# Graph-attention kernel: first pass and edge pass with position marks, weights in PSUM, other load and store order

### What does this kernel compute?

```python
# x = x + GAT(layernorm(x))
xh = (x @ W).reshape(N, H, D)
a_src = jnp.einsum('nhd,hd->nh', xh, att_src)
a_dst = jnp.einsum('nhd,hd->nh', xh, att_dst)
e = jax.nn.leaky_relu(a_src[src] + a_dst[dst], 0.2)
m = jax.ops.segment_max(e, dst, num_segments=N)
e = jnp.exp(e - m[dst])
denom = jax.ops.segment_sum(e, dst, num_segments=N)
msg = xh[src] * (e / denom[dst])[:, :, None]
out = jax.ops.segment_sum(msg, dst, num_segments=N).reshape(N, H * D) + bias
# then: batch norm over nodes, residual; 8-expert top-2 FFN; segment sum of
# layernormed rows over the edges, projected; slice attention
```

### What was edited?

The marks compare a lane number kept in PSUM with the place in the tile of the last edge of the same destination (`seat_e`, made once by a scan in the first phase), instead of destinations broadcast from DRAM with destinations. The weights are also written to PSUM and the messages read them there. The masks are turned ahead of the logits; the gathers take their indices from `src_e` directly. Two batches are gathered in `spread_phase` instead of one. The other loads of the first phase wait for the edges; the node tables are stored per body. Gathers into 125 rows become gathers into 128 rows. Many hardware loops (Fori) become Python loops, and the residual is no longer stored and reloaded around the experts.

```diff
 # first_phase, SyncE
+            sp.wait_ge(edges_f, 1)
+            sp.dma_start(k.dst_pad..., dstq[:, :]).then_inc(pad_out, 16)
             sp.wait_ge(zeroed, 1)
+            sp.wait_ge(x_in, 16)
             for h in range(H):
                 sp.dma_start(k.adst_edge..., zeros[:, :]).then_inc(cleared, 16)
+            for i in range(NT // TB):
+                sp.wait_ge(taken, (i + 2) * TB)
+                sp.dma_start(adst_rows[:, i * TB:(i + 1) * TB, :], k.xh[:, i * TB:(i + 1) * TB, XW:RW]).then_inc(out_done, 16)
 # first_phase, ScalarE
+            act.wait_ge(edges_in, 64)
             act.dma_start(w[:, :, 0:C], k.a["L0_gnn_W"]...)
...
+            for i in range(NT // TB):
...
+                if i:
+                    store(i - 1)
+            store(NT // TB - 1)
-            act.wait_ge(taken, NT + TB)
-            act.dma_start(k.xh_tab..., k.xh[:, :, 0:XW]).then_inc(out_done, 16)
-            act.dma_start(k.adst_tab..., k.xh[:, :, XW:RW]).then_inc(out_done, 16)
 # first_phase, VectorE
+            me(dve, v.scalar_tensor_tensor(out=seat0[:, :], in0=same[:, 1:J * EP + 1], scalar=-1.0, in1=minus[:, :], op0=ALU.add, op1=ALU.mult))
+            me(dve, v.tensor_tensor_scan(seat[:, ::-1], same[:, 1:J * EP + 1][:, ::-1], seat0[:, ::-1], 0.0, ALU.mult, ALU.add))
-            with dve.Fori(0, NT) as t:
-                v.tensor_scalar(tile_of(trash, t)[:, 0:EP], tile_of(window, t), k.node[:, bass.ds(t, 1)], None,
-                                ALU.is_lt, ALU.add, accum_out=before[:, bass.ds(t, 1)])
+            for t in range(NT):
+                v.tensor_scalar(trash[:, t, 0:EP], window[:, t, :], k.node[:, t:t + 1], None, ALU.is_lt, ALU.add, accum_out=before[:, t:t + 1])
 # spread_phase, GpSimd (HERE = 2)
-            for t in range(SB):
-                pool.indirect_dma_start(out=k.slots[0][0][:, t, :], ...)
+            for b in range(HERE):
+                for t in range(SB):
+                    pool.indirect_dma_start(out=k.slots[b][0][:, t, :], ...)
 # edge_phase
-                sp.dma_start(dstb[s][:, :], dst_rows[bass.ds(b, 1), :].to_broadcast([EP, SB * EP])).then_inc(dstb_in[s], 16)
-                nc.gpsimd.tensor_copy(ix[s][:, :], k.src_e[:, bass.ds(b * SB, SB)]).then_inc(ix_made, 1)
+            for b in range(HERE, NB):
+                if b >= R:
+                    pool.wait_ge(sums, b * SB + SB)
                 for t in range(SB):
-                    ...in_offset=bass.IndirectOffsetOnAxis(ap=ix[s][:, t:t + 1], axis=0)
+                    ...in_offset=bass.IndirectOffsetOnAxis(ap=k.src_e[:, b * SB + t:b * SB + t + 1], axis=0)
-                    v.tensor_tensor(same[s % 2], dstb[s % 2], k.dst_e[...] broadcast, ALU.is_equal)
+                    v.tensor_tensor(same[s % 2], lane (PSUM) broadcast, k.seat_e[...] broadcast, ALU.is_equal)
-                        v.tensor_tensor(f, f, rows[s][:, t0:t1, C:C + H]... broadcast, ALU.mult)
+                        v.tensor_tensor(f, f, weight[:, t0 * H:t1 * H] (PSUM)... broadcast, ALU.mult)
+                    nc.scalar.activation(weight, shifted[:, :, :]..., ACT.Exp).then_inc(weights_made, 1)
 # into 128 rows instead of 125: window, mains, chain, ys and their indices
-        ys = sb("ys", [P, 2, NT, C])
+        picked = sb("ys", [128, 2, NT, C])
+        ys = picked[0:P, :, :, :]
 # the residual stays in SBUF
-            sp.dma_start(k.x1_tab.rearrange("(t p) c -> p t c", p=P), k.res[:, :, :]).then_inc(xn_out, 16)
-            sp.dma_start(k.res[:, :, :], k.x1_tab.rearrange("(t p) c -> p t c", p=P)).then_inc(x1_in, 16)
-            dve.wait_ge(x1_in, 16)
 # norm_stats and others
-    with dve.Fori(0, NT) as t:
-        v.bn_stats(k.stats[:, bass.ds(t, 1), :]..., tile_of(k.res, t))
+    for t in range(NT):
+        v.bn_stats(k.stats[:, t, :], k.res[:, t, :])
```

More of the change, by code:

```diff
@@ L112, in setup @@
     k.ones = k.sb("ones", [128, 128])
+    k.lane = k.sb("lane", [128, EP])
     k.res = k.sb("res", [P, NT, C])
@@ L229, in _, with store @@
             act.sem_inc(xt_made, TB)
-            with act.Fori(0, NT // TB) as i:
+            xh_rows = k.xh_tab.rearrange("(t p) c -> p t c", p=P)
+            def store(i):
+                act.wait_ge(taken, (i + 2) * TB)
+                act.dma_start(xh_rows[:, i * TB:(i + 1) * TB, :], k.xh[:, i * TB:(i + 1) * TB, 0:XW]).then_inc(out_done, 16)
+            for i in range(NT // TB):
                 for s in range(TB):
@@ L244, in _ @@
             nc.gpsimd.memset(zeros[:, :], 0.0).then_inc(zeroed, 1)
+            nc.gpsimd.iota(minus[:, :], pattern=[[0, J], [-1, EP]], base=0, channel_multiplier=0, allow_small_or_imprecise_dtypes=True).then_inc(placed, 1)
             nc.gpsimd.memset(k.ones[:, :], 1.0)
+            nc.gpsimd.iota(k.lane[:, :], pattern=[[1, EP]], base=0, channel_multiplier=0, allow_small_or_imprecise_dtypes=True)
+            for rows in (tiles_i[:, :], k.main_rows[:, :], k.chain_rows[:, :], k.places[:, :, :]):
+                nc.gpsimd.memset(rows, 0)
             me(pool, nc.gpsimd.memset(k.ident[:, :], 0.0))
@@ L260, in _ @@
             pe.wait_ge(consts, 1)
-            for b, t in enumerate((dstq, srcq, same, same)):
+            for b, t in enumerate((dstq, srcq, same, same, seat)):
                 for j in range(J):
@@ L272, in _ @@
             pe.wait_ge(banks_read, 1)
-            with pe.Fori(0, NT // TB) as i:
+            for i in range(NT // TB):
                 for s in range(TB):
@@ L351, in _ @@
             norm_body(0)
-            with dve.Fori(0, NT // TB - 1) as i:
-                me.loop(i, TB)
+            for i in range(NT // TB - 1):
                 norm_body(i + 1)
                 take_body(i)
-                me.end(NT // TB - 1)
             take_body(NT // TB - 1)
             dve.wait_ge(windows_in, 16 * NT)
-            with dve.Fori(0, NT) as t:
-                v.tensor_scalar(tile_of(trash, t)[:, 0:EP], tile_of(window, t), k.node[:, bass.ds(t, 1)], None,
-                                ALU.is_lt, ALU.add, accum_out=before[:, bass.ds(t, 1)])
+            for t in range(NT):
+                v.tensor_scalar(trash[:, t, 0:EP], window[:, t, :], k.node[:, t:t + 1], None, ALU.is_lt, ALU.add, accum_out=before[:, t:t + 1])
             me(dve, v.memset(mark[:, :], 0.0))
@@ L393, in norm_stats @@
     v = k.nc.vector
-    with dve.Fori(0, NT) as t:
-        v.bn_stats(k.stats[:, bass.ds(t, 1), :].rearrange("p a s -> p (a s)"),
-                   tile_of(k.res, t))
+    for t in range(NT):
+        v.bn_stats(k.stats[:, t, :], k.res[:, t, :])
     norm_factors(k, dve, deviations, roots)
@@ L481, with edge_phase @@
 R = 4
+HERE = 2
 def rows_slots(k, name, width, slots, ctx):
     return [(k.sb(f"{name}_rows{s}", [EP, SB, width], F32, ctx), k.gather_sem(f"{name}_rows_in{s}")) for s in slots]
-def edge_phase(k, name, table, weighted, here):
+def edge_phase(k):
     nc, st = k.nc, k.steps
     ctx = ExitStack()
-    sums_w = C + H if weighted else C
-    out_w = RW if weighted else C
+    sums_w = C + H
     BK = 7
@@ L500, in edge_phase @@
     with ctx:
[L501 to L504, removed]
+        sb = lambda n, s, d=F32: k.sb(f"gat_{n}", s, d, ctx)
+        sem = lambda n: k.sem(f"gat_{n}")
         same = [sb(f"same{s}", [EP, SB, EP]) for s in range(2)]
[L506 to L516, removed]
+        outs = [sb(f"outs{s}", [EP, SB, RW]) for s in range(2)]
+        logit0, logit, shifted = (sb(n, [EP, SB, H]) for n in ("logit0", "logit", "shifted"))
+        mask8 = sb("mask8", [EP, 2, SB, H])
+        masks = sb("masks", [SB * H, 2 * EP])
+        maxima = sb("maxima", [SB * H, EP])
+        outs_free, lanes, outs_out = sem("outs_free"), sem("lanes"), [sem(f"outs_out{s}") for s in range(2)]
+        same_made, mask_made, masks_turned, masks_in = sem("same_made"), sem("mask_made"), sem("masks_turned"), sem("masks_in")
+        logits_made, logits_turned = sem("logits_made"), sem("logits_turned")
         maxima_made, maxima_turned, maxima_in, less_max = sem("maxima_made"), sem("maxima_turned"), sem("maxima_in"), sem("less_max")
@@ L519, in edge_phase @@
         block = ctx.enter_context(nc.Block())
+        turned_logit, turned_mask = k.ps[0][0:SB * H, 0:EP], k.ps[0][0:SB * H, 0:2 * EP]
+        running, weight = k.ps[0][0:SB * H, EP:2 * EP], k.ps[0][:, EP:EP + SB * H]
+        turned_max, lane = k.ps[0][:, 2 * EP:2 * EP + SB * H], k.ps[0][:, 3 * EP:4 * EP]
         @block.sync
         def _(sp):
-            out_rows = k.parts[0:ET * EP, 0:out_w].rearrange("(b t e) c -> e b t c", t=SB, e=EP)
-            dst_rows = k.dst_pad.rearrange("(b e) -> b e", b=NB)
+            out_rows = k.parts[0:ET * EP, :].rearrange("(b t e) c -> b e t c", t=SB, e=EP)
@@ L525, in _ @@
             sp.sem_inc(outs_free, 2)
-            def load(b, s, guarded=True):
-                if guarded:
-                    sp.wait_ge(same_made, b)
-                sp.dma_start(dstb[s][:, :], dst_rows[bass.ds(b, 1), :].to_broadcast([EP, SB * EP])).then_inc(dstb_in[s], 16)
```

(135 more changed lines are left out.)

190 lines of the change are left out of this document (67 added, 123 removed).

### What does the profiler show before the change?

One profiled execution on the slowest core, in us unless ns is written; L12 is line 12 of the kernel. 1 busy time (PEld: TensorE's weight loads), 2 busy tenths in 40 slices (PEclk: granted clock), 3 DMA queues, 4 the chain that ended last, 5 costly groups with the idle time before them and its releaser, 6 DMA issues. The chain is left out here.

```text
span 2574.7 us, 30295 instructions
## 1 busy us (share of the span) xinstructions
PE 1408.0 (55%) x6534; PEld 1142.1 (44%) x6535; DVE 1049.7 (41%) x2083; ACT 460.2 (18%) x1262; POOL 1246.6 (48%) x1282
## 2 busy tenths in 40 slices
PE   0503444444443113567997899601655565657877
PEld 0303333333332012457997799501443444445556
DVE  4604333333333177733334444542232333346543
ACT  0103323323332001123444333100000000002210
POOL 1357777777774670002330333363777777711320
PEclk8756666767666556557999899755787777769988
DMA  2125666666665400232224333452333333310001
GB/s 98 56 44 167 213 222 221 225 219 222 222 224 170 127 19 13 78 106 84 72 71 128 113 107 108 115 119 93 104 106 104 106 104 106 104 29 1 0 0 50
DMA packets 190807, 287.65 MB, mean 112 GB/s; under 512 B 38599, under 2 KB 153346, under 8 KB 190664
## 3 DMA queue, kind: packets, MB, share of 16 engines
q0 software_dynamic: 58736, 134.19, 18.6%
q1 hardware_dynamic: 122076, 145.80, 17.3%
q10 hardware_dynamic: 9950, 7.12, 1.0%
HBM read 199.04 MB, written 87.82 MB: 111 GB/s over the span
## 5 line engine op out<-in xcount | busy, mean ns | idle before, releaser
L558 POOL DMA_INDIRECT gat_rows<-xh_tab,gat_ix x378 | 439.6, 1163 | 133.3 <-issue 111.9
L792 PE MATMUL bank<-sum_rows,sum_hot 128*125 x896 | 294.2, 493 | 317.1 <-SPq L766 274.0
L775 POOL DMA_INDIRECT sum_rows<-xn_tab,src_e x392 | 370.6, 945 | 168.4 <-issue 116.0
L792 PEld LDWEIGHTS bank<-sum_rows,sum_hot 128*125 128x125 f32 x896 | 212.6, 248 | 398.8 <-issue 357.5
L626 PE MATMUL bank<-gat_rows,gat_same 128*128 128x264 f32 x784 | 238.2, 475 | 87.4 <-DVE gat_rows L599 87.4
L626 PEld LDWEIGHTS bank<-gat_rows,gat_same 128*128 128x128 f32 x784 | 186.0, 242 | 135.4 <-issue 94.7
L813 DVE TENSOR_TENSOR sums<-sums,bank 125x256 f32 x224 | 94.0, 421 | 349.1 <-PE bank L792 338.9
L1440 POOL COPY e_ix<-slot_token 128x1 int32 x112 | 20.4, 183 | 379.2 <-PEq L1489 218.7
L646 ACT COPY gat_outs<-bank 128x264 f32<-128x264 f32 x392 | 148.3, 378 | 163.0 <-PE bank L626 145.6
L1635 DVE TENSOR_TENSOR e_h<-e_gated,bank 128x342 f32<-128x342 f32 (+1 forms) x112 | 57.1, 510 | 235.2 <-ACT e_gated L1585 235.2
L1443 POOL DMA_INDIRECT e_x<-xn_tab,e_ix x112 | 108.9, 972 | 88.4 <-POOL e_ix L1440 87.6
(11 more groups left out here) (422 smaller groups left out, 2936.0 us busy)
## 6 DMA issues: line engine op xcount, KB each, us to landing
parts<-gat_outs SPq DMA_DIRECT2D x28, 1904.0 KB, 8.1
gat_dstb<-dst_pad SPq DMA_DIRECT2D x28, 896.0 KB, 5.5
y_tab<-e_y SPq DMA_DIRECT2D x112, 128.0 KB, 2.5
w_raw<-in_L_ffn_w_dram SPq DMA_DIRECT2D x32, 256.0 KB
e_y<-y_tab SPq DMA_DIRECT2D x56, 128.0 KB, 2.0
sum_rows<-xn_tab,src_e POOLq DMA_INDIRECT x392, 2.7
gat_rows<-xh_tab,gat_ix POOLq DMA_INDIRECT x378, 3.9
xh_tab<-xh ACTq DMA_DIRECT2D x1, 3222.7 KB
```

Source lines behind the costliest of these rows:

```text
L558: pool.indirect_dma_start(out=rows[s][:, t, :], out_offset=None, in_=table, in_offset=bass.IndirectOffsetOnAxis(ap=ix[s][:, t:t + 1], axis ...
L775: pool.indirect_dma_start(out=rows[:, at // IP % (RING * GPAIRS), at % IP, :], out_offset=None, in_=k.xn_tab, in_offset=bass.IndirectOffse ...
L792: m = nc.tensor.matmul(k.ps[s][0:P, 0:C], hot[u][:, s, c, :], rows[:, bass.ds(slot, 1), c, :].rearrange("p a c -> p (a c)"), start=(c == 0 ...
```

### What were the times without the change?

| quantity | before |
| --- | --- |
| time, median of 3 runs | 2573.34 us |
| profiled execution, its own time | 2576.65 us |
| its span | 2574.7 us |
| busy PE / DVE / ACT / POOL | 1408.0 / 1049.7 / 460.2 / 1246.6 us |
| granted TensorE clock, mean | 0.737 |
| 300 to 500 us: busy PE / DVE / ACT / POOL | 92.8 / 72.5 / 61.7 / 153.9 us |
| 300 to 500 us: share of the DMA engines, rate | 0.67, 221 GB/s |
| store of a batch of sums, issue to landing | 8.1 us |

### Did it help?

Faster: a run takes 5.4% less time than it did.

In four runs beside the kernel before on the same chip, the changed kernel took 2432.39 us (2431.57 to 2433.14) and the kernel before 2571.39 us (2569.34 to 2575.88). The ratio is 0.9457, with a 95% interval of 0.9441 to 0.9473: 139 us less. The forecast was 2415 us.

A forecast was written before the change was run, and what follows sets the result against it. GpSimd's issue of 378 gathers was taken to set the edge pass's pace. Savings of 92 (edge pass), 37 (first phase), 19 (combination and chain rows) and 10 (other loops) sum to 158 us: 2415 us, range 2388 to 2445.

The forecast's parts named there:

- the extra 0.2 us: Edge pass: each gather's extra 0.2 us over the sum pass's comes from marks and messages, all operands in SBUF, holding GpSimd up.
- The rival: Edge pass: DMA traffic, not VectorE, holds the gathers, so 1163 ns stays; about 2590 us; chance of slower 0.02.
- The edge-pass term: Edge pass: a batch costs GpSimd 17.8 us instead of 21.2; 3.4 x 27 batches = 92 us less.
- the 0.3 us per batch allowed for other VectorE work: Edge pass: a batch at 17.5 us of GpSimd becomes 17.8 with what other VectorE work still stretches.
- nothing else takes over: Edge pass: other engines need about 14 us per batch and the DMA queues lose the broadcast loads, so none becomes limiting.
- The second prefetched batch: Spread: prefetching a second batch only moves its 17.5 us of issue there from the edge pass.
- The step that failed: First phase, 37 us: edges at 8 us instead of 28.24 (20 less, 3 back for seats), loop gaps 9.5, small table 11.
- The smaller terms: Outside edge pass and first phase: combination 13 us, chain rows 6, other unrolled loops 10.
- The combination: Combination: 50 gathers into 128 rows instead of 125 save 0.25 us each, and the reload goes: 13 us.
- The 10 us for other loops without gaps: Other loops of the kernel: unrolling them gives 10 us.
- The 6 us for the chain rows of the node phase: Chain rows: 25 gathers into 128 rows instead of 125 save 0.25 us each where waited for: 6 us.

### Why was the prediction right in kind and 17 us off?

**The main cause of the measured outcome** is that GpSimd issues the edge pass's gathers faster, because VectorE's long instructions no longer read two operands from SBUF while it does. The forecast took the extra 0.2 us that each gather needed over those of the sum pass to be this, and the runs show it. In the kernel before a gather took 1163 ns in the mean, in the changed one 948. With the messages' weights put back in SBUF and nothing else, the gathers took 1081 ns and the kernel 54 us more; with the marks' lane numbers put back too, 1147 ns and 77 us more. These costs are counted from a second measurement of the changed kernel, in which it took 148 us less than the kernel before; counted from the first, 139 us less, they are 46 and 69 us. The gathers' busy time grew by 49 and 73 us. Either way the place of two operands is half of the gain. The rest, by the traces, is mainly 25 us in the first phase, 23 in the index copies and idle time around the gathers, 11 in the combination and 10 in other loops. In the traces a gather beside such an instruction takes 1.6 to 2.8 us to issue, and 0.95 beside the same instruction with one operand in PSUM. VectorE itself gained nothing: a message instruction took 2025 ns before and 2017 after, the marks 2023 and 2018. The Trainium skill, page "SBUF — State Buffer", section "SBUF: two separate sides", says that VectorE and GpSimd share a pair of ports under an exclusive lock, taken for a whole instruction, and that a VectorE operation with two SBUF inputs takes it against a GpSimd operation that reads SBUF. The traces agree for the issue of a gather: with the messages' operands both in SBUF, two gathers begun beside two messages were each done 0.8 to 0.9 us after the message that they began beside had ended. The same section says that GpSimd can't write the descriptors of a DMA while VectorE runs in a mode that uses two ports; here two SBUF inputs had that effect. In these traces a gather is held for what is left of the instruction that it begins beside, and the longest, 2.8 us, is one whole instruction of 2.0 us and the 0.8. So a batch's messages, 4.0 us of VectorE, cost GpSimd 1.9 us, and its marks, 2.0 us, cost 0.9.

**The rival** was that DMA traffic stretched the gathers, so that 1163 ns would stay and the time rise to 2590 us. With the 28 broadcast loads put back, and the rate up from 219 to 275 GB/s, the gathers took 946 ns and the kernel 4 us more, within the noise. The rival is out.

**The edge-pass term** was 92 us; the stage gave 102. It set 17.8 us of GpSimd per batch against 21.2, 3.4 less in 27 batches. Measured in the edge pass as busy time, idle time and index copies, it is (439.6 + 133.3 + 5.5) / 27 = 21.4 us before and (345.2 + 116.2 - 5.6 at the phase's start) / 26 = 17.5 after, 3.9 less. Two small things were off: the 21.2 left out the 5.5 us of the index copies themselves, and the 0.3 us per batch allowed for other VectorE work beside the gathers did not come, since 14 gathers at 0.95 us with 0.30 between them are the 17.5. That nothing else takes over held: at 948 ns per gather GpSimd still waits for TensorE's sums for only 2.7 us in the whole pass. The second prefetched batch was neutral, as said: the spread with it grew by 17.9 us (68.7 to 86.6), what a batch costs in the edge pass.

**The step that failed** is in the first phase, sized at 37 us: it gave 25. The forecast said that the edges, alone in the queues, would be there at 8 us, a figure with no measurement behind it. They came at 20.19, after 28.24 before. Their loads were of 97 partitions, and the profile shows what these ran at:

```profile
4.00:8.00 4.00, 0.00 (x0) 0.00 (x0) 0.00 (x0) 0.00 (x0) 0.20 (x2) 1.00 0.06 25
8.00:12.00 4.00, 0.00 (x0) 0.00 (x0) 0.00 (x0) 0.00 (x0) 0.00 (x0) 1.00 0.07 24
...
24.00:50.00 26.00, 5.97 (x24) 4.39 (x24) 23.35 (x68) 0.00 (x0) 2.38 (x2) 0.69 0.34 117
```

These are windows of the changed kernel; the last two numbers of a row are the share of the 16 DMA engines and GB/s. While only the edges load, the share is 0.06 to 0.07, one engine of 16, and 25 GB/s; while the nodes load, in rows of 125 partitions, it is 0.34, 5 of 16, and 117 GB/s. The two arrays' 397 KB at 25 GB/s are 16 us. So the loads were slow by their shape, not by their company, and putting them first could take away only the company. Split into 96 rows and one, they were done at 5.6 us, and the kernel took 12 us less (the first phase 14 by the traces), what the term lacked. The Trainium skill, page "DMA: Bandwidth & Descriptors", section "Why a DMA increments its semaphore by 16 and not by 1", says that a DMA uses the largest number of engines up to 16 that divides the number of rows on both sides; 97 gives 1, 125 gives 5 and 96 gives 16, and the trace agrees. The other parts of this term came as forecast: the counts follow each other at 0.27 us without the 0.24 us gaps, and the 12.7 us between VectorE's end and the first scatter became 1.4 (11 forecast). The forecast had read these 12.7 us as the 25.91 us issue of the small table. That issue ended at 132.42 us, before VectorE was done; what the phase still waited for was a transfer, the table's own behind the large one by the order of the kernel: from 140 us to the first scatter at 147.62 no compute engine works, and the DMA engines move 7 GB/s. The remedy was right, its reason not quite.

**The smaller terms.** The combination was to give 13 us and gave 11.4. The gathers into 128 rows take 967 ns instead of 1233, and the last group of rows is there 14.7 us sooner after the phase's start. But from there to the first gather of the sum pass 49.6 us pass, 46.4 before: the store of the normed rows, whose issue takes 21.6 us instead of 18.4, took 3 us back. Why it does is open. Storing and reloading the residual again made the kernel 3 us slower, within the noise. The 10 us for other loops without gaps are there, 4.4 in the router and 5.4 at the end. The 6 us for the chain rows of the node phase are not. The 25 gathers are issued in 949 instead of 1201 ns, 6.3 us less, yet the rows are there 41.9 us after the phase's start, 41.0 before. The DMA summaries of that stretch show the limit move, first the kernel before, then the changed one (packets, MB, share of 16 engines, where 5 engines of 16 would be 31.25%; then the median us from a gather's issue to its landing):

```profile
q0 software_dynamic: 3200, 3.43, 31.2%
...
gn_chain<-chains,chain_row POOLq DMA_INDIRECT x25, 3.9
```

```profile
q0 software_dynamic: 1200, 3.48, 90.2%
...
gn_chain<-chains,chain_row POOLq DMA_INDIRECT x25, 8.2
```

The same bytes in fewer packets now keep the DMA engines busy for 90% of the stretch, at the same rate, and a gather lands 8.2 us after its issue, not 3.9. The issue of the last gather ends at 775.9 us and the rows are used at 786.1, so the engines that move the rows, not GpSimd, set this end. Why they take so long there was not tried. And the experts, forecast unchanged, took 6.5 us more. Before the first gather of rows the weights take 60.7 us in the changed kernel and 54.9 before. They do so with the residual's table back as well (60.7), so its absence is not the reason; what is, stays open.

Together: 158 us were forecast, and the two profiled spans differ by 143.6. 12 us missing in the first phase, 6.5 in the experts and 3.6 in the chain and node phases (2.4 of the 6), 1.6 in the combination and 0.7 in the sum pass, against 10 more from the edge pass, are that difference. That the total came within 17 us is in part luck: 24 us of misses are partly covered by the 10 that the edge pass gave beyond its forecast. The remaining 3 us lie between single profiled runs and medians, and since the same kernel took 9 us less on another chip (2423.17), the part of the 17 us that is a chip's own can't be told.

### What carries over to other kernels?

When GpSimd's indirect DMAs set the pace, look at what VectorE runs beside the long ones: if it reads two operands from SBUF, a copy of the small, broadcast one in PSUM gave some 70 to 77 us here, at no cost in VectorE's own time. Before sizing a load as "alone in the queues", read the share of the DMA engines in a window where it runs: a row count such as 97 left 15 of 16 idle, and two loads of 96 and 1 rows were 14 us faster than one. And take the whole sequence of an engine for the time per batch, copies and the idle time in front of them included, not its largest group.

### What did the runs show that was not expected?

- A gather into 125 rows takes longer to issue than one into 128: 1233, 1244 and 1201 ns in three groups before, 967 ns and 949 ns for the first and last of these after, the last of them with VectorE nearly idle beside it. It isn't that more rows are always quicker: in both kernels four gathers into 98 rows, of 8 values each, took 968 and 963 ns.
- Scans with all operands in SBUF hold gathers up too. In the spread of the kernel before, the scans' line and three gathers beside them read:

```profile
196.21 9.03 DVE L478 TENSOR_TENSOR_SCAN filled<-cont_q,sparse 98x512 f32<-98x512 f32 x8
...
198.49 1.93 POOL L452 DMA_INDIRECT gat_rows<-xh_tab,src_e  x1 [0.30 <-issue]
200.73 1.93 POOL L452 DMA_INDIRECT gat_rows<-xh_tab,src_e  x1 [0.30 <-issue]
202.96 1.93 POOL L452 DMA_INDIRECT gat_rows<-xh_tab,src_e  x1 [0.30 <-issue]
```

- The same gathers of chain rows, once into 125 and once into 128 rows, move 3.4 MB in 3200 and in 1200 packets, and the second form keeps the DMA engines three times as busy (31.2% and 90.2%) at the same rate (96 and 94 GB/s). 31.2% is the share of five engines of 16 that are always busy.
